# DLRM tower with a compressed interaction network: GpSimd's sum of ScalarE's product banks in another order and at another width

**Trace summary.** One profiled execution on the slowest core, in us unless ns is written; L12 is line 12 of the kernel. 1 busy time (PEld: TensorE's weight loads), 2 busy tenths in 40 slices (PEclk: granted clock), 3 DMA queues, 4 the chain that ended last, 5 costly groups with the idle time before them and its releaser, 6 DMA issues.

```text
span 2474.9 us, 68697 instructions
## 1 busy us (share of the span) xinstructions
PE 2330.4 (94%) x14174; PEld 1177.3 (48%) x14174; DVE 2277.5 (92%) x9404; ACT 2108.7 (85%) x7910; POOL 1904.7 (77%) x1878
## 2 busy tenths in 40 slices
PE   1699999999999999999999999999999999999998
PEld 0355544454445544444454444444454555444443
DVE  6499999999999999999999999999999999999995
ACT  4589888898888988888988888888898898888884
POOL 7488888887778888888778888888777777777663
PEclk6799999999999999999999999999999999999999
DMA  5133333333333333333333333333333333333331
GB/s 168 28 69 71 70 70 62 70 71 68 60 70 70 71 61 70 71 65 66 69 68 71 66 66 70 67 64 70 67 66 64 69 69 68 68 61 68 68 60 37
DMA packets 150316, 168.61 MB, mean 68 GB/s; under 512 B 111956, under 2 KB 115671, under 8 KB 150264
## 3 DMA queue, kind: packets, MB, share of 16 engines
q0 software_dynamic: 43008, 137.39, 30.1%
q1 hardware_dynamic: 107256, 30.73, 5.6%
HBM read 12.82 MB, written 0.00 MB: 5 GB/s over the span
## 4 chain that ended last, share of the span: by engine, by line
DMA 23%; POOL 20%; PE 17%; ACT 16%; issue 13%; DVE 9%; DVEq 1%; ACTq 1%; POOLq 0%; SPq 0%
DMA work<-work 23%; PE y L469 13%; POOL part L346 12%; ACT work L567 11%; DVE acc L781 5%; POOL part L349 4%; PE m L459 3%; POOL psum L352 2%; ACT work L597 2%; POOL emb L294 2%; ACT zh L595 2%; DVEq L96 1%; ACT zst L592 1%; ACTq L96 1%; DVE mpw L822 0%
## 5 line engine op out<-in xcount | busy, mean ns | idle before, releaser
L469 PE MATMUL y<-whi,xT 128*128 128x512 f16 x6144 | 2009.5, 380 | 60.2 <-DVE acc L781 48.0
L567 ACT ACTIVATE work<-y,xc 128x128 f32<-128x128 f32 x5632 | 1600.6, 418 | 193.8 <-PE y L469 189.6
L781 DVE SCALAR_TENSOR_TENSOR acc<-y,xc,acc 128x128 f32<-128x128 f32 x5632 | 1650.6, 340 | 39.7 <-PE y L469 30.2
L469 PE MATMUL y<-wlo,xT 128*128 128x512 f16 x3072 | 1166.6, 380 | 0.0
L469 PEld LDWEIGHTS y<-whi,xT 128*128 128x128 f16 x6144 | 598.6, 97 | 721.5 <-issue 109.3
L346 POOL TENSOR_TENSOR part<-part,work 128x512 f32<-128x512 f32 x384 | 487.4, 1269 | 140.6 <-DMA work<-work 115.9
L469 PEld LDWEIGHTS y<-wlo,xT 128*128 128x128 f16 x3072 | 300.8, 98 | 223.1 <-issue 1.0
L357 POOL TENSOR_TENSOR zl<-work,zh 128x1152 f16<-128x1152 f32 x128 | 344.7, 2693 | 8.1 <-ACT work L597 8.1
L326 POOL DMA_DIRECT2D work<-work x256 | 229.0, 895 | 121.7 <-ACT work L567 120.8
L294 POOL DMA_INDIRECT emb<-tbl,ids_sb x192 | 202.3, 1054 | 45.1 <-issue 43.9
L346 POOL TENSOR_TENSOR part<-work 128x512 f32<-128x512 f32 x128 | 162.4, 1269 | 89.3 <-DMA work<-work 57.3
(11 more groups left out here) (102 smaller groups left out, 1877.7 us busy)
## 6 DMA issues: line engine op xcount, KB each, us to landing
work<-work POOLq DMA_DIRECT2D x256, 512.0 KB, 4.7
xT<-hi SPq DMA_TRANSPOSE x256, 3.2
xT<-lo SPq DMA_TRANSPOSE x256, 2.4
emb<-tbl,ids_sb POOLq DMA_INDIRECT x192, 2.6
xx<-w SPq DMA_DIRECT2D x4, 768.0 KB, 8.4
work<-w SPq DMA_DIRECT2D x4, 768.0 KB, 14.4
x0T<-x0hl SPq DMA_TRANSPOSE x128, 2.2
wt_sb<-W_top SPq DMA_DIRECT2D x1, 768.0 KB, 13.2
```

Of the source, the lines that this page charges most:

```text
L469: ins = nc.tensor.matmul(dst[:], xT[layer][:, parity, a, :], w[layer][:, cols], start=i == 0, stop=i == 2)
L567: nc.scalar.activation(prods[layer][:, a, k * P:(k + 1) * P], bank[:, k * P:(k + 1) * P], ACT.Copy, scale=xc[layer][:, parity, j:j + 1]).t ...
L781: ins = nc.vector.scalar_tensor_tensor(dst, y, col, mine, ALU.mult, ALU.add)
```

**Timings so far.**

| what | value |
|---|---|
| time, median of 3 (lowest to highest) | 2476.67 us (2476.27 to 2476.93) |
| the profiled execution: time, span | 2476.69 us, 2474.9 us |
| busy PE, DVE, ACT, POOL | 94%, 92%, 85%, 77% |
| PE idle before `y` matmuls (L469), most of it for VectorE's `acc` (L781) | 60.2 us, 48.0 us |
| DVE idle before `merge`'s first add (L790), most of it for `psum` (L352) | 83.1 us, 81.9 us |
| POOL idle before `part` adds that take `part` and `work` (L346), most of it for the DMA | 140.6 us, 115.9 us |
| accumulating DMA: issues, KB each, us from issue to landing | 256, 512.0, 4.7 |
| two steps in a steady stretch (1601.45 to 1638.53) | 37.08 us, of which DVE busy 35.08 and PE 35.73 |

**Reference program.**

```python
def _cin_layer(xi, x0, W, b):                  # xi (512, Fi, 32), x0 (512, 48, 32)
    Wr = W.reshape(Fi, F0, -1)                 # (Fi, 48, 128)
    out = jnp.einsum('nie,nje,ijo->noe', xi, x0, Wr) + b[None, :, None]
    return jax.nn.relu(out)
xs = [x0]
for W, b in ((W1, b1), (W2, b2), (W3, b3)):
    xs.append(_cin_layer(xs[-1], x0, W, b))
z = jnp.concatenate(xs, axis=1).sum(axis=-1)
h = jnp.maximum(jnp.concatenate([z, dense_ctx], axis=1) @ W_top1 + b_top1, 0.0)
h = jnp.maximum(h @ W_top2 + b_top2, 0.0)
y = h @ W_top3
```

**Patch.** In `sum_rest` the banks that the DMA leaves out (two in layer 0, one in layer 1) are summed, and the result is folded once from 512 to 256 columns into a new tile `rest`. In `sum_all`, behind the landing of the DMA, banks 0 and 1 are added to each other at 512 columns, folded to 256, and `rest` is added at 256 columns; the last fold to 128 is as before. `sum_rest` does nothing for layer 1 before the change except a wait; now it waits for that layer's last bank of products and folds it.

```diff
-SUMS = [n - 1 for n in NA]
+SUMS = [n for n in NA]
...
+        rest = [sb(f"rest{l}", [P, 2 * P]) for l in (2, 3)]
...
             def sum_rest(layer, tile):
-                wait(pool, s_sum[layer], tile * SUMS[layer])
+                s, n = s_sum[layer], tile * SUMS[layer]
+                a = prods[layer][:, 2 * ADDED, :]
+                wait(pool, s, n)
+                written(layer, tile, 2 * ADDED)
                 for m in range(2 * ADDED + 1, NA[layer]):
                     written(layer, tile, m)
-                    pool.tensor_tensor(part[layer][:], prods[layer][:, m - 1, :], prods[layer][:, m, :],
-                                       ALU.add).then_inc(s_sum[layer], 1)
+                    pool.tensor_tensor(part[layer][:], a, prods[layer][:, m, :], ALU.add).then_inc(s, 1)
+                    a = part[layer][:]
+                    n += 1
+                    wait(pool, s, n)
+                pool.tensor_tensor(rest[layer][:], a[:, 0:2 * P], a[:, 2 * P:4 * P], ALU.add).then_inc(s, 1)
 
             def sum_all(layer, tile):
-                s, n = s_sum[layer], tile * SUMS[layer] + NA[layer] - 2 * ADDED - 1
+                s, n = s_sum[layer], tile * SUMS[layer] + NA[layer] - 2 * ADDED
                 p, a = prods[layer], part[layer]
                 wait(pool, s_dma[layer], (tile + 1) * 16)
-                if NA[layer] == 2 * ADDED + 1:
-                    written(layer, tile, 2 * ADDED)
                 wait(pool, s, n)
-                for m in range(ADDED):
-                    rest = p[:, 2 * ADDED, :] if m == 0 and NA[layer] == 2 * ADDED + 1 else a[:]
-                    pool.tensor_tensor(a[:], rest, p[:, m, :], ALU.add).then_inc(s, 1)
-                    n += 1
-                    wait(pool, s, n)
+                pool.tensor_tensor(a[:], p[:, 0, :], p[:, 1, :], ALU.add).then_inc(s, 1)
+                wait(pool, s, n + 1)
                 pool.tensor_tensor(a[:, 0:2 * P], a[:, 0:2 * P], a[:, 2 * P:4 * P], ALU.add).then_inc(s, 1)
-                wait(pool, s, n + 1)
+                wait(pool, s, n + 2)
+                pool.tensor_tensor(a[:, 0:2 * P], a[:, 0:2 * P], rest[layer][:], ALU.add).then_inc(s, 1)
+                wait(pool, s, n + 3)
                 wait(pool, s_m[layer], tile)
                 pool.tensor_tensor(psum[layer][:], a[:, 0:P], a[:, P:2 * P], ALU.add).then_inc(s, 1)
```

**Estimate beforehand.** The prediction took VectorE, 92% busy, to set the pace with TensorE close behind. It summed 14 us in the last block and 2 us with gathers to 16 us, so 2461 us, range 2444 to 2480.

**Effect.** The kernel now needs 1.3% less time.

| what | before | after |
|---|---|---|
| time, median | 2476.80 us (2476.27 to 2478.03) | 2444.06 us (2442.43 to 2445.66) |
| ratio, 95% interval | | 0.9867 (0.985 to 0.9884) |
| span of the profiled execution | 2474.9 us | 2442.9 us |
| from VectorE's first merge to the 193rd (the three blocks that gather or copy for the next) | 1767.5 us | 1753.7 us |
| from there to the 256th (the last block) | 583.3 us | 566.1 us |

The change saves 32.7 us by the medians and 32.0 us in the spans of the profiled executions: 13.8 us in the blocks with gathers, 17.2 us in the last block, the rest at the two ends. First the page's part 5 of the kernel after. The columns are: line, engine, operation, output and inputs, shapes, count | busy us, mean ns | idle us before, what ended most of it.

What follows compares the result with a forecast made beforehand.

Steps and rivals of the forecast that it cites:

- The last block: 14 us forecast: Last block, GpSimd idle ahead of the landing: fold free, both tails shorten, 0.85 us wait goes in 16 pairs, about 14 us.
- a wait of 0.85 us: Last block: VectorE's wait before the merge, about one per pair of steps, forecast to go.
- With gathers: 2 us forecast: Blocks with gathers, GpSimd not idle ahead of the landing: some 0.1 us for each of 48 pairs, 2 us taken.
- 5 us at most: Blocks with gathers: upper limit on the gain, from some 0.1 us remaining for each of 48 pairs.
- The 0.4 us: With gathers, layer 0's sum: gains 0.54 us behind a layer 1 sum ending about 0.15 us later, net 0.4 us.
- the 1.27 us of the pair that was read: With gathers: VectorE's wait before the merge, about one per pair of steps, of which 0.4 us would go.
- The 0.26 us: With gathers, the pair's other step: `psum` later by 0.8 - 0.54 = 0.26 us, as GpSimd has no DMA wait there.
- A further loss of 0.15 us at layer 1's merge: With gathers: the later layer 1 sum reaches the merge 0.15 us late; given only as part of the slower case.
- VectorE's 92%: Whole kernel: VectorE, 92% busy, sets the pace; GpSimd can give back only its idle time before the merge, 81.9 us.
- The price of the fold ahead: Ahead of the landing: a 0.73 us fold, about 0.8 us with its gap, both layers; free only where GpSimd would idle.
- The strongest way to a slower kernel: With gathers: 0.15 and 0.26 us outweigh the 0.4 us, eating the 14 us, 2482 us; slower by over 0.2%: chance 0.15.

**Why the time moved further than predicted.**

The main cause of the measured 32.7 us (2476.8 to 2444.1) is the one forecast: GpSimd's tail, its work from the DMA's landing to `psum`, is 0.54 us shorter, and VectorE waited for `psum` before its merge. That wait fell from 83.1 to 55.6 us, 27.5 us of the 32.7. Two runs, to be compared with the changed kernel's 2444.1 us, isolate it. With the same GpSimd instructions, but the new fold placed behind the landing, the kernel took 2503.4 us and the wait was 131.3 us. With the short tail and no fold ahead (that kernel's sum lacks the banks that the DMA leaves out) it took 2402.1 us and the wait was 16.4 us. The direction and the mechanism were right; the size was half of it (15.7 us forecast against the 2476.7 us of before), and two terms of the sum were too small.

**The last block: 14 us forecast, 17.2 us measured.** The forecast was that both tails shorten and that a wait of 0.85 us in each of 16 pairs of steps goes. It went: summed over the timeline's rows, the wait before layer 0's merge in the step without x0 work fell from 14.2 to 0.3 us. In the other step it rose from 0.5 to 2.1 us, a cost that this term left out. All waits for `psum` in this block, but for the program's last, fell from 17.9 to 3.9 us, so by the 14 us forecast. The rest came from a gain that the term left out: VectorE's two small instructions on x0's scale, `mx` and `mp`, were held up by 4.9 us there instead of 8.2 us (what that is, stands below). The change made for one layer only shows more: layer 1's half alone already took the last block to 566.2 us, where the whole change took 566.1 us, and layer 0's half alone to 569.0 us. Their effects do not add, since there was only one wait to lose in a pair.

**With gathers: 2 us forecast, 13.8 us measured. This is the step that failed.** The prediction took 0.4 us less wait before layer 0's merge in one step of a pair (the step without x0 work), 0.26 us more in the other, since VectorE seemed to take `psum` the moment it was ready, and kept 0.1 us a pair, "5 us at most", of which it took 2 us. Its own terms leave 0.14 us a pair, 6.7 us.
- The 0.4 us was right: over 48 pairs that wait fell from 42.8 to 23.0 us, 0.41 us a pair. The wait itself was 0.89 us on average before, and not the 1.27 us of the pair that was read.
- The 0.26 us was too much: the other wait rose from 9.8 to 17.1 us, 0.15 us a pair. One pair of rows, in which VectorE did not wait at all, had been read for 48 pairs.
- A further loss of 0.15 us at layer 1's merge, which the prediction feared and left out of its sum, did not occur: before and after, VectorE waited at most 0.3 us in all at layer 1's merges in these blocks.
- So the merge waits alone gave 12.7 us. VectorE's other idle time, mostly for `y`, fell by 3.5 us; that a shorter stall of VectorE stalls TensorE less behind it fits this, but no run tested it.
- Against that the holding-up of VectorE's small instructions grew by 6.6 us. Some 4 us of gain stay unexplained, 2 us of them in gaps of at most 0.15 us between VectorE's instructions.

**What the prediction did not see.** It read VectorE's 92% as work. Of that, some 40 us was the holding-up of instructions on two numbers per partition, `mx` and `mp`, which last 0.15 us each alone and here stood until a GpSimd instruction ended. Cutting these two into single columns saved 27.0 us in the kernel before and 20.4 us in the changed one. It is also part of why layer 0's half of the change alone is the better kernel: 2418.1 us, 26 us under the whole. There the wait for `psum` before layer 0's merge in the step without x0 work nearly goes (from 42.8 to 5.5 us with gathers), the distance of 4.7 us between merge and `mp` mostly no longer meets GpSimd's add, and the excess over 0.15 us in the blocks with gathers falls from 31.6 to 7.1 us. With layer 1's half as well, the fold for layer 1 stands where `mx` and `mp` come, the excess is 38.3 us, and the wait for `psum` in these blocks is 19.3 us longer than with layer 0's half alone. That the excess costs time is shown by the cut; the reason for its fall in the layer 0 kernel is read from the timelines.

**The price of the fold ahead** was argued right: free where GpSimd idles, paid where it does not. Leaving the fold out and keeping the short tail gained 43.5 us more in the blocks with gathers and 0.9 us more in the last.

**The strongest way to a slower kernel** that the prediction gave, a loss of 0.4 us in each of 48 pairs and 2482 us, did not come. It rested on 0.15 us at layer 1's merge and 0.26 us in the other step, both overestimates; even as given they make up 0.41 us against the gain of 0.4 us, so the loss of 0.4 us a pair does not follow from them.

**What to carry to other kernels.**

Moving work from behind a landing to ahead of it is cheap where the engine idles ahead of it (here 0.9 us in the last block, 43.5 us with gathers), and each part of such a change should be priced by itself: layer 0's half alone saves 58.7 us and both together 32.7 us. Before a busy share is taken for work, compare the mean with the shortest of each small instruction; one with a mean of 726 ns and a shortest of 151 ns hides a wait that no list of waits shows. A wait of one pair of rows is no average: sum the waits by their place in the pattern over the whole stretch before multiplying.

**What the runs showed of the hardware.**

VectorE's TENSOR_SCALAR on 128x2 numbers in SBUF, `mx` and `mp`, was held until an instruction of GpSimd ended. The view by line of the kernel before, and below it of the changed kernel with the cut, shows the spread of `mp` (duration ns, shortest/median/longest):

```profile
L748 DVE TENSOR_SCALAR mp<-mx x64: 151/1135/1271, 68.3 to 2342.1; 128x2 uint32<-128x2 uint32 x64
```

```profile
L756 DVE TENSOR_SCALAR mp<-mx x128: 135/143/154, 68.3 to 2290.8; 128x1 uint32<-128x1 uint32 x128
```

In the kernel before, 48 of the 128 `mx` and `mp` instructions lasted over 0.25 us, and in the changed one 91; each of them ended within 0.05 us of the end of a GpSimd instruction. Adds, subtractions, the `spread` copy and also gathers held them. A gather of 1.07 us did so only in part: an `mx` that began 0.17 us into one took 0.15 us, of those that began between 0.35 and 0.60 us into one some were held to its end and some were not, and of those that began between 0.60 and 0.88 us all were. The longest record is 1.83 us in the kernel before (an `mx` behind the subtraction `zl`) and 1.84 us in the changed one. The latter is one of 5 there that began beside the `spread` copy and lasted to the end of the fold behind it, whose record begins some 0.3 us before the copy's ends. The instructions of one column were never held, and neither was VectorE's RECIPROCAL on two columns, at most 0.17 us.

The Trainium skill, page "SBUF — State Buffer", section "Who interferes with whom", says that VectorE and GpSimd share a pair of SBUF ports, that a `tensor_scalar` in one of the 2-port modes takes it, and that the later of the two blocks for the whole instruction of the other. The traces agree: each hold ends with an instruction of GpSimd, and `mx` or `mp` lasts up to 1.84 us for it. The Trainium skill's page "VectorE: DVE Perf Modes", section "What auto-detection actually checks", gives as a condition of such a mode a single source and the destination in SBUF, with outermost non-unit dimensions that are both even or equal. Two columns meet it, and they were held. Of the `mx` and `mp` of one column none was held (at most 0.154 us).

TensorE seems to leave little more to gain. In the kernel with layer 0's half alone one pair of steps took 35.56 us, and TensorE was busy in 35.53 us of it, at a granted clock of 1.00. The view shows: stretch, its us, then the busy us (instructions) of PE, PEld, DVE, ACT and POOL, TensorE's granted clock as a share of full speed, the DMA share and GB/s.

```profile
1601.69:1637.25 35.56, 35.53 (x222) 18.19 (x221) 34.29 (x147) 32.43 (x125) 31.25 (x32) 1.00 0.38 70
```
